# Softplus's three parts in another order, with GpSimd's sum as the last product, in a two-way state-space scan

### What is the reference?

```python
x = silu(causal_conv(x, conv_w, conv_b))
xdbl = jnp.einsum('bld,ed->ble', x, xp_w)
...
delta = jax.nn.softplus(jnp.einsum('blr,dr->bld', dt, dt_w) + dt_b)
def step(h, inp):
    u_t, d_t, B_t, C_t = inp
    dA = jnp.exp(d_t[..., None] * A)
    h = dA * h + (d_t * u_t)[..., None] * B_t[:, None, :]
    return h, jnp.einsum('bdn,bn->bd', h, C_t)
...
return 0.5 * (f + r)                
```

### What does the change do?

In softplus ScalarE makes the logarithm after the negation instead of before it. GpSimd waits for three parts instead of four. TensorE takes the products in the order vpos, e_log, e_one instead of e_one, e_log, vpos, and waits for GpSimd's sum ahead of the third product of the forward half instead of ahead of the first. No instruction that computes is added or removed.

```diff
@@ -579,9 +579,11 @@
                                               skip_group_check=True)
                 mm.then_inc(s_proj, 1)
 
-            def add_parts(d):
-
-                for n, part in enumerate((e_one, e_log, vpos)):
+            def add_parts(U, d):
+
+                for n, part in enumerate((vpos, e_log, e_one)):
+                    if n == 2 and d == FWD:
+                        pe.wait_ge(s_rest, U + 1)
                     mm = nc.tensor.matmul(p_bank[:, :], eye, part[:, px(d)],
                                           start=(n == 0), stop=(n == 2))
                 mm.then_inc(s_proj, 1)
@@ -666,10 +668,9 @@
             project_dt(u[0], REV, 0)
             pe.wait_ge(s_evac, 5)
             pe.wait_ge(s_soft, 4)
-            pe.wait_ge(s_rest, 1)
-            add_parts(FWD)
+            add_parts(0, FWD)
             pe.wait_ge(s_evac, 7)
-            add_parts(REV)
+            add_parts(0, REV)
             pe.wait_ge(s_evac, 9)
             turn_du()
             pe.wait_ge(s_evac, 10)
@@ -697,9 +698,8 @@
                     project_bc(u[1 - h], w_next)
                 elif s.kind == "ds":
                     if s.d == FWD:
-                        pe.wait_ge(s_rest, U + 2)
                         pe.wait_ge(s_soft, 4 * U + 8)
-                    add_parts(s.d)
+                    add_parts(U + 1, s.d)
                 elif s.kind == "out":
 
                     at_least(pe, s_gate, U)
@@ -803,11 +803,11 @@
                     nc.scalar.activation(e_one[:, :], e_abs[:, :], ACT.Identity,
                                          bias=1.0).then_inc(s_soft, 1)
                 elif part == 2:
-                    nc.scalar.activation(e_log[:, :], e_abs[:, :], ACT.Ln,
+                    act.wait_ge(s_soft, 4 * U + 2)
+                    nc.scalar.activation(e_one[:, :], e_one[:, :], ACT.Identity, scale=-1.0,
                                          bias=1.0).then_inc(s_soft, 1)
                 else:
-                    act.wait_ge(s_soft, 4 * U + 2)
-                    nc.scalar.activation(e_one[:, :], e_one[:, :], ACT.Identity, scale=-1.0,
+                    nc.scalar.activation(e_log[:, :], e_abs[:, :], ACT.Ln,
                                          bias=1.0).then_inc(s_soft, 1)
 
             def make_decay(U, h, s, f, turn):
@@ -1067,7 +1067,7 @@
 
             def add_rest(U):
 
-                pool.wait_ge(s_soft, 4 * U + 4)
+                pool.wait_ge(s_soft, 4 * U + 3)
                 nc.gpsimd.tensor_tensor(e_one[:, :], e_one[:, :], e_abs[:, :], ALU.add).then_inc(s_rest, 1)
 
             add_rest(0)
```

### Where does the old version spend its time?

How to read it: one execution, slowest core, us unless ns; L and a number is a source line. 1 busy time by engine, 2 the same in 40 slices (tenths; PEclk the granted TensorE clock), 3 DMA queues, 4 the chain that set the end, 5 groups by cost and what they waited for, 6 DMA issues and landing times. The chain is left out here.

```text
span 26162.2 us, 619226 instructions
## 1 busy us (share of the span) xinstructions
PE 21266.9 (81%) x232762; PEld 8516.7 (33%) x232762; DVE 23807.5 (91%) x13865; ACT 18603.1 (71%) x31333; POOL 21474.8 (82%) x9220
## 2 busy tenths in 40 slices
PE   7888888888888888888888888888888888886572
PEld 3333333333333333333333333333333333332220
DVE  8999999999999999999999999999999999997421
ACT  6777777777777777777777777777777777775232
POOL 7989889888999888888888898888889889886000
PEclk9999999999999999999999999999999999998786
DMA  7788888878888888878888887888888888886958
GB/s 207 210 210 210 209 209 210 209 209 209 210 210 210 209 210 209 209 208 209 209 209 208 208 210 210 208 208 209 209 209 210 208 209 210 208 210 170 205 123 183
DMA packets 3506710, 5369.91 MB, mean 205 GB/s; under 512 B 631922, under 2 KB 1716098, under 8 KB 3491858
## 3 DMA queue, kind: packets, MB, share of 16 engines
q1 hardware_dynamic: 3503368, 5326.59, 79.4%
HBM read 4644.95 MB, written 679.71 MB: 204 GB/s over the span
## 5 line engine op out<-in xcount | busy, mean ns | idle before, releaser
L1065 POOL TENSOR_TENSOR read_r<-read_r,c_r 128x1024 f32<-128x1024 f32 x4096 | 9669.7, 2361 | 2471.9 <-DVE read_r L980 2447.4
L1047 POOL TENSOR_TENSOR drive<-du_f,b_f 128x1024 f32<-128x1024 f32 x4096 | 9701.8, 2369 | 41.3 <-DMA b_f<-bc_spread 41.3
L980 DVE TENSOR_TENSOR_SCAN read_r<-decay_r,place 128x1024 f32<-128x1024 f32 x4096 | 9322.7, 2276 | 32.3 <-ACT decay_r L834 23.7
L970 DVE TENSOR_TENSOR_SCAN place<-place,drive 128x1024 f32<-128x1024 f32 x3584 | 8155.1, 2275 | 61.0 <-POOL drive L1047 32.8
L834 ACT ACTIVATE decay_r<-delta_r,a_neg 128x508 f32<-128x508 f32 x8192 | 5323.6, 712 | 187.4 <-DMA delta_r<-delta_spread 143.2
L823 ACT ACTIVATE place<-delta_f,a_neg 128x508 f32<-128x508 f32 x8192 | 5304.7, 678 | 38.3 <-DMA delta_f<-delta_spread 34.7
L622 PE MATMUL place<-b_diag,du_cols 64*32 64x256 f32 x131072 | 4968.3, 414 | 2.8 <-issue 2.8
L989 DVE TENSOR_TENSOR read_f<-place,c_f 128x1024 f32<-128x1024 f32 x3584 | 4383.3, 1223 | 409.9 <-DVE place L970 16.4
L612 PE MATMUL place<-b_diag,du_cols 128*32 128x16 f32 x8192 | 970.1, 194 | 2526.0 <-DVE read_f L989 2445.7
L612 PEld LDWEIGHTS place<-b_diag,du_cols 128*32 128x32 f32 x8192 | 672.5, 114 | 5674.4 <-DVE read_f L989 2732.1
L638 PE MATMUL y_bank<-read_f,sel_f 128*32 128x512 f32 x16384 | 2409.2, 663 | 0.2 <-DVE read_f L989 0.2
(11 more groups left out here) (121 smaller groups left out, 22132.2 us busy)
## 6 DMA issues: line engine op xcount, KB each, us to landing
b_diag<-b_image SPq DMA_DIRECT2D x2048, 512.0 KB, 8.0
du_f<-du_spread SPq DMA_DIRECT2D x2048, 256.0 KB, 4.9
delta_r<-delta_spread SPq DMA_DIRECT2D x2048, 256.0 KB, 4.8
delta_f<-delta_spread SPq DMA_DIRECT2D x2048, 256.0 KB, 5.9
b_f<-bc_spread SPq DMA_DIRECT2D x2048, 256.0 KB, 4.4
c_f<-bc_spread SPq DMA_DIRECT2D x2048, 256.0 KB, 5.8
c_r<-bc_spread SPq DMA_DIRECT2D x4096, 128.0 KB, 4.9
xt<-in_xs SPq DMA_DIRECT2D x1024, 128.0 KB, 3.8
```

Source lines behind the costliest of these rows:

```text
L970: nc.vector.tensor_tensor_scan(out, place[place_of(turn, h, 2 * f)][:, :], drive[:, drive_slot(turn, h, f), :], 0.0, ALU.mult, ALU.add).th ...
L980: nc.vector.tensor_tensor_scan(read_r[:, r_slot(turn, h, r), :][:, ::-1], r_decay(r), place[place_of(turn, h, 2 * r + 1)][:, ::-1], 0.0, A ...
L1047: nc.gpsimd.tensor_tensor(by_two(drive[:, drive_slot(turn, h, f), :]), du_f[h][:, jj(f), :], two(b_f[:, m, :]), ALU.mult).then_inc(s_drive, 1)
L1065: nc.gpsimd.tensor_tensor(slot, slot, c.rearrange("p m (s t) -> p s m t", s=2), ALU.mult).then_inc(s_read_r, 1)
```

### How fast was the old version?

| what | value |
|---|---|
| time, median of 3 runs | 26186.27 us (26174.28 to 26198.84) |
| profiled execution: its time, its span | 26163.96 us, 26162.2 us |
| scan stage, 100 to 23,900 us: VectorE busy | 23090.92 of 23800.00 us |
| the same: GpSimd, TensorE, ScalarE busy | 21347.96, 20033.07, 17916.62 us |
| the same: share of the DMA engines, granted TensorE clock | 0.81, 0.92 of full speed |

### What was expected?

The prediction took VectorE to bound the scan stage and 225 of its 240.9 us of wait for ScalarE's copy of delta to go, nothing lost elsewhere: 26,186 - 225 = 25,961 us, range 25,910 to 26,100.

### Faster or slower?

Run time went down by 0.9%.

The changed kernel takes 25950.69 us (median of 4 runs, 25941.25 to 25955.33) against 26192.56 us for the kernel before, run beside it (4 runs, 26174.28 to 26200.28): ratio 0.991, 95% interval 0.9898 to 0.9922. That is 242 us less. The two profiled executions are 212 us apart (26163.96 and 25951.69 us), since that of before was 29 us quicker than its median.

A forecast was written before the change was run, and what follows sets the result against it.

The forecast's parts named there:

- What bounds the kernel, and which wait counts: Scan stage: VectorE bounds it; its product of delta and u waits 240.9 us for ScalarE's copy of delta.
- How much earlier the copy comes: Scan-stage units: with two products started before GpSimd's sum ends, ScalarE's copy of delta comes 1.1 to 2.1 us earlier.
- The sum: Whole kernel: 225 of 240.9 us of VectorE's wait removed, nothing lost elsewhere, 26,186 - 225 = 25,961 us.
- the longest waits: VectorE's waits for the delta copy: the longest, 2.7 us, would not go in full.
- The rival: Scan stage: waiting units have TensorE late, or DMA or decays become VectorE's next wait; about 26,180 us; within 0.2%: 0.12.
- The decays and the DMA engines: Scan stage, part of the rival: the decays or the DMA engines, 81% busy, might become VectorE's next wait.
- ScalarE's negation directly behind its addition: Softplus on ScalarE: negation directly follows the addition it waits for; nothing lost, as ScalarE is busy only 75%.
- GpSimd's earlier permission: GpSimd's sum: its earlier permission is worth nothing, since GpSimd is held by its own queue.

### Why was the prediction right?

**The main cause.** TensorE now makes two of delta's three products while GpSimd still adds, and not behind its sum, so ScalarE's copy of delta comes earlier. VectorE bounds the scan stage, and the time fell because its product of delta and u hardly waits for that copy any more: 275.9 us in 270 places over the whole run before, 85.5 us in 39 after. With TensorE's part of the change alone (the order of the products and the place of the wait) the kernel took 25955.35 us against 26179.44 before; with the new order but the wait put back ahead of the first product it took 26203.78 us.

**What bounds the kernel, and which wait counts.** The prediction named VectorE and this one wait, and held. No other wait of VectorE in the stage grew by more than 6 us.

**How much earlier the copy comes.** The prediction priced the products at the 1.6 to 1.9 us a pair that they had taken, partly at the lower clock, and had the copy come 1.1 to 2.1 us earlier. This term was too small. In units where TensorE is free 2.2 us before GpSimd ends, the copy ended 5.2 us after GpSimd before and 1.8 after the change, 3.4 us earlier. Two of the three products leave the chain, and the third runs at the upper level (1.00), where TensorE had work while GpSimd added. The prediction did not ask why a pair took 1.6 to 1.9 us and not the 1.02 us that it takes at a granted clock of 1.00. The error did no harm, since VectorE mostly lacked less than 1.1 us (in all but 7 of the 230 units in which TensorE had been free and VectorE waited).

**Why there was a wait at all.** That is what the prediction lacked. Those 230 waits, 195.4 us, all stood behind products that ran slow: 4.1 us and more for the three, in place of 2.84. In 171 of these units TensorE had worked at a granted clock of 1.00 and then been free for 1.9 to 2.3 us when GpSimd ended, and the clock fell during the products (in one, 2.40 us of idle time, then 0.62 and 4.53 us). In the other 59 the clock was at the lower level already before the idle time; what took it there was not followed up. Two changes took the cause apart. With two spare products ahead of the wait, and all three real ones still behind it, the real ones were granted 1.00 (0.87 at least) in the 352 units in which TensorE had been free over 0.8 us, and VectorE waited in only 17 of them (6.7 us). That kernel gained 90 us only (26089.67 us), because the spare work held TensorE up where it came after GpSimd's end: VectorE waited 138.8 us there instead of 46.0. With a single product behind the wait and none ahead, the product ran at under 0.8 of the clock in 222 units, and VectorE waited in one of them (25915.53 us; TensorE also has less work in it). Either the upper clock or the shorter chain suffices where TensorE is free in time; the change brings both, and adds no work.

The Trainium skill, "TensorE: Matmul & The Clock Gate", section "What's actually happening", says that the gate is set "based on how busy the PE has been recently", with 1.2 and 2.4 GHz as its two levels. The trace agrees: in the unit with 2.40 us of idle time it is 1.00 up to GpSimd's end and 0.62 over the products behind, and it is 0.50, the lower level, over the single product of one unit of the kernel that makes only that one.

**The sum.** Foreseen were 225 of 240.9 us of wait removed, and 25,961 us. Removed were 184.7 us in the stage (240.9 to 56.2), or 190.4 over the run. The prediction held back 16 us for the longest waits; what it did not subtract are the units in which TensorE comes to the products over 2 us after GpSimd is done. They had 46.0 us of the wait before and have all 56.2 us of it after. Yet the stage became 217.6 us shorter: VectorE's last product with the gate (line 1000) starts at 23818.2 instead of 24035.8. The rest is a cost of each wait that the list of waits doesn't hold: without a wait, the product of delta and u begins on average 0.08 us before the scan ahead of it ends, and takes 0.664 us, with one 0.692. For 231 fewer waits that is 231 x 0.11 = 25 us; 190 + 25 = 215 of the 217.6. So one term was 40 us too large and another of 25 us was missing. The two errors nearly cancel, so that the time came within 10 us of the forecast is in part luck (some 25 us of scatter in the runs of before, and 242 us between the medians).

**What stays.** The 37 waits in the stage, 1.5 us each, stand mostly 556 us apart, which is twelve units of 46.3 us. Twelve units are one pass of the loop of six tiles. Each layer has 21 passes, and in 40 of the 42, all but the first of each layer, TensorE has idle time for which the list of waits knows no releaser ("issue"):

```profile
PE p_bank L561 <- issue: 91.7, 40, 3.3
```

In the pass at 13,148 us the granted clock falls to 0.54 behind 2.56 us of idle time in which TensorE waited for VectorE, and stays at 0.50; then come 1.88 us of the unexplained idle time. TensorE reaches the products at 13,160.8, 3.5 us after GpSimd is done, so there is nothing to overlap. In the 12 us ahead of each of these idle times the DMA queue 14, marked "instruction", moves 5 to 9 packets, and elsewhere in the stage at most 2 in 12 us, so the loading of code may be what TensorE waits for. That is read from the timing, and not tried.

**The rival.** The prediction's strongest way to no gain was that waits might sit in units where TensorE comes late. In part it was so: 38 of 268 waits, 46.0 us, sat there, and they stayed. But the other 230 sat where TensorE had been free before GpSimd's end, 171 of them where it had been free longest. The decays and the DMA engines (81% busy before and after) made no new wait. ScalarE's negation directly behind its addition takes 1057 ns on average in place of 1040 and cost nothing: ScalarE's and GpSimd's part alone gave 0.9997 (0.9987 to 1.0006), which also bears out that GpSimd's earlier permission is worth nothing.

**Not per product.** With one product ahead of the wait and two behind it, the kernel took 25971.06 us, 91% of the gain (220 of 242 us, each against the kernel before run beside it). VectorE mostly lacked less than 1.1 us, and in the commonest kind of unit the copy came 2.7 us after GpSimd with one product moved, for 5.0 us before and 1.8 with both. So the first product moved buys almost all.

### What carries over to other kernels?

When an engine that runs its instructions in order waits for the last of several inputs, put the work on the inputs that are ready ahead of that wait; here the reordering moved no work to another engine and gave 0.9%. Price a wait on TensorE twice, as idle time and as the lower clock of what follows it: look at the granted clock before, in and behind the wait. Split the waits by whether the engine in the middle of the chain came early or late, since only the early ones can be overlapped. And ask how much the bounding engine lacks, since nothing beyond that is gained.

### What did the runs show of the hardware?

- Where TensorE had worked at a granted clock of 1.00 and then been idle for 1.9 to 2.4 us, the products behind ran at the lower level for part of their time in 171 of 194 units (4.53 us for 2.84 in one of them). In 23 they did not; what sets these apart is open. With work in place of the idle time the clock behind it was 1.00 in all 281 such units with two spare products, and in all 251 of the changed kernel.
- The granted clock over a stage does not rank kernels: the kernel before had 0.92, the changed one 0.95, the one with a single product 0.92 again, and it was 35 us faster than the changed one and 276 us faster than the one before.
- A wait of VectorE's 128x512 product out of p_bank costs about 0.11 us more than its idle time: the overlap of 0.08 us with the instruction ahead is lost and the instruction takes 0.028 us longer.
- In 40 of the 42 passes of the loop, all but the first of each layer, TensorE has 1.8 to 3.3 us of idle time without a releaser, with 5 to 9 packets of the "instruction" queue in the 12 us ahead of it, for at most 2 elsewhere. That one causes the other was not tried.
